# Attention core of a graph network: order of the row maximum, grouping of the score products, and a third of the subtractions on GpSimd

## The diff under test

VectorE takes the maximum of a tile ahead of the low part that stood before it in the same pass of the loop. TensorE issues the three score products of a tile in one pass instead of two. Every third low part (steps 0, 3, 6, ...) is computed on GpSimd with a semaphore of its own, so those who need a low part (the products, and the exponential that reuses its buffer) wait on two semaphores with the counts of either engine.

```diff
--- before.py
+++ after.py
@@ -2291,10 +2291,18 @@
             "scored", "most", "shift", "zeros_made", "ones_made"))
         turned_s, exp_s, hi_s, lo_s, used, evicted, tot_s = (ph.sem(x) for x in (
             "turned", "exp", "hi", "lo", "used", "evicted", "total"))
-        shift_turned, rows_s = ph.sem("shift_turned"), ph.sem("shift_rows")
+        shift_turned, rows_s, lo_pool_s = ph.sem("shift_turned"), ph.sem("shift_rows"), ph.sem("lo_pool")
         qk_in = [ph.sem(f"qk_in{k}") for k in range(SETS)]
         shift_in = [ph.sem(f"shift_in{k}") for k in range(SETS)]
         LOADS = 8
+
+        def low_on_pool(n):
+            return n % 3 == 0
+
+        def wait_low(engine, n):
+
+            engine.wait_ge(lo_s, n + 1 - (n + 3) // 3)
+            engine.wait_ge(lo_pool_s, (n + 3) // 3)
 
         def sums_at(h, c):
 
@@ -2339,6 +2347,12 @@
                 pool.wait_ge(zeros_s, SETS)
                 for k in range(SETS):
                     pool.memset(k_ones[k][HC:HC + 2, :].bitcast(F32), 1.0).then_inc(ones_s, 1)
+                for n in range(HEADS * STEPS):
+                    if low_on_pool(n):
+                        nt, m = TURNS[n % STEPS // NT][1], keys_of(n % NT)
+                        pool.wait_ge(hi_s, n + 1)
+                        pool.tensor_tensor(p_lo[n % RING][0:m, 0:nt * P], e[n % ERING][0:m, 0:nt * P],
+                                           p_hi[n % RING][0:m, 0:nt * P], ALU.subtract).then_inc(lo_pool_s, 1)
 
             @block.tensor
             def _(pe):
@@ -2384,7 +2398,7 @@
                         pe.wait_ge(v_hi_s, NT)
                         pe.wait_ge(v_lo_s, NT)
                         pe.wait_ge(v_step, 4)
-                    pe.wait_ge(lo_s, n + 1)
+                    wait_low(pe, n)
                     bank, first = sums_at(h, c)
                     if s == 0 and h * NC + c >= 2:
                         pe.wait_ge(evicted, h * NC + c - 1)
@@ -2412,10 +2426,10 @@
                     if n >= LAG:
                         products(n - LAG)
                     j, part = NT + (n + AHEAD) // 3, (n + AHEAD) % 3
-                    if j < HEADS * NT and part:
-                        if j % NT == 0 and part == 2:
+                    if j < HEADS * NT and part == 2:
+                        if j % NT == 0:
                             pe.wait_ge(rows_s, j // NT)
-                        scores(j, (0, 1) if part == 1 else (2,))
+                        scores(j, (0, 1, 2))
                     if part == 1 and j % NT == 0 and j <= HEADS * NT:
                         turn_shift(j // NT - 1)
 
@@ -2439,7 +2453,7 @@
                     m = keys_of(n % NT)
                     act.wait_ge(turned_s, n + 1)
                     if n >= ERING:
-                        act.wait_ge(lo_s, n - ERING + 1)
+                        wait_low(act, n - ERING)
                     act.activation(e[n % ERING][0:m, 0:nt * P], turned[n % 3][0:m, 0:nt * P], ACT.Exp,
                                    scale=HC ** -0.5).then_inc(exp_s, 1)
                     if n:
@@ -2516,13 +2530,13 @@
                     largest(j)
                     value_low(j)
                 for n in range(-AHEAD, HEADS * STEPS + LAG + 2):
-                    if 1 <= n <= HEADS * STEPS:
-                        second_part(n - 1)
                     j, part = NT + (n + AHEAD) // 3, (n + AHEAD) % 3
                     if part == 1 and j % NT == 0 and j <= HEADS * NT:
                         take_shift(j // NT - 1)
                     if part == 2 and j < HEADS * NT:
                         largest(j)
+                    if 1 <= n <= HEADS * STEPS and not low_on_pool(n - 1):
+                        second_part(n - 1)
                     if n >= NT + LAG + 1 and n % NT == LAG + 1:
                         g = n // NT - 1
                         evict(g // NC, g % NC)
```

## What the kernel has to compute

```python
qkv = qkv.reshape(b, s, 3, H, head_dim).transpose(2, 0, 3, 1, 4)
q, k, v = (qkv[0], qkv[1], qkv[2])
attn = jax.nn.softmax(jnp.einsum('bhqd,bhkd->bhqk', q, k) * scale, axis=-1)
out = jnp.einsum('bhqk,bhkd->bhqd', attn, v)
```

## Baseline

| | |
|---|---|
| median of three runs | 5164.28 us (5163.85 to 5169.02) |
| time of the profiled execution | 5161.71 us |
| span of the profiled execution | 5160.1 us |
| busy: TensorE / its weight loads / VectorE / ScalarE / GpSimd | 4235.1 / 3121.7 / 2468.9 / 1286.7 / 394.9 us |
| attention core within the span | about 4489 to 5063 us |
| granted TensorE clock, 4560 to 5064 us | 1.00 of full speed in every stretch read |

### Its profile

How to read it: one execution, slowest core, us unless ns; L and a number is a source line. 1 busy time by engine, 2 the same in 40 slices (tenths; PEclk the granted TensorE clock), 3 DMA queues, 4 the chain that set the end, 5 groups by cost and what they waited for, 6 DMA issues and landing times. The chain is left out here.

```text
span 5160.1 us, 80043 instructions
## 1 busy us (share of the span) xinstructions
PE 4235.1 (82%) x30415; PEld 3121.7 (60%) x30415; DVE 2468.9 (48%) x4576; ACT 1286.7 (25%) x2773; POOL 394.9 (8%) x604
## 2 busy tenths in 40 slices
PE   4775399999998599999997997877388469777778
PEld 4775255555554355555555886867288357655567
DVE  7764533333333533333334445479623733466764
ACT  2333211111110111111111221278213211155563
POOL 4663000000000000000000000000200300000000
PEclk9887699999999799999998998989699769899999
DMA  1345311111110211111111004244231214312212
GB/s 39 89 91 135 110 52 49 50 51 52 53 52 12 82 53 52 51 51 51 52 51 44 28 19 143 75 122 128 103 111 46 90 59 141 86 42 63 46 38 83
DMA packets 339374, 354.06 MB, mean 69 GB/s; under 512 B 165718, under 2 KB 287768, under 8 KB 338883
## 3 DMA queue, kind: packets, MB, share of 16 engines
q1 hardware_dynamic: 206478, 262.20, 17.5%
q0 software_dynamic: 10528, 52.71, 3.1%
q10 hardware_dynamic: 122004, 34.01, 3.0%
HBM read 271.30 MB, written 77.41 MB: 68 GB/s over the span
## 5 line engine op out<-in xcount | busy, mean ns | idle before, releaser
L819 PE MATMUL rgcn_sums<-rgcn_counts,x_part 128*128 128x512 f16 (+1 forms) x5760 | 1022.3, 339 | 5.3 <-issue 5.3
L819 PEld LDWEIGHTS rgcn_sums<-rgcn_counts,x_part 128*128 128x128 f16 x5760 | 560.9, 98 | 458.5 <-issue 7.6
L791 PE MATMUL rgcn_prod<-rgcn_w_hi,rgcn_m_hi 128*128 128x384 f16 x2160 | 706.4, 327 | 23.1 <-issue 13.6
L791 PE MATMUL rgcn_prod<-rgcn_w_lo,rgcn_m_hi 128*128 128x384 f16 x2160 | 706.2, 327 | 0.0
L791 PE MATMUL rgcn_prod<-rgcn_w_hi,rgcn_m_lo 128*128 128x384 f16 x2160 | 706.1, 327 | 0.0
L849 ACT ACTIVATE rgcn_m_hi<-rgcn_mean 128x512 f16<-128x512 f32 (+1 forms) x324 | 172.7, 551 | 1771.0 <-DVE rgcn_mean L883 1631.9
L894 DVE SCALAR_TENSOR_TENSOR rows<-rgcn_prod,rgcn_unscale,rows 128x384 f32<-128x384 f32 x360 | 221.8, 616 | 576.0 <-PE rgcn_prod L791 576.0
L883 DVE TENSOR_TENSOR rgcn_mean<-rgcn_sums,rgcn_inv 128x512 f32<-128x512 f32 (+1 forms) x288 | 161.0, 587 | 671.3 <-PE rgcn_sums L819 661.4
L204 PE MATMUL adj_acc<-adj_hot_column,adj_hot_source 128*128 128x144 f16 x4000 | 305.3, 237 | 100.7 <-ACT adj_count L360 77.6
L204 PEld LDWEIGHTS adj_acc<-adj_hot_column,adj_hot_source 128*128 128x128 f16 x4000 | 287.0, 103 | 104.8 <-issue 93.0
L791 PEld LDWEIGHTS rgcn_prod<-rgcn_w_hi,rgcn_m_hi 128*128 128x128 f16 x2160 | 211.9, 98 | 165.9 <-issue 15.6
(11 more groups left out here) (380 smaller groups left out, 7756.6 us busy)
## 6 DMA issues: line engine op xcount, KB each, us to landing
rgcn_counts<-edge_counts SPq DMA_DIRECT2D x320, 128.0 KB, 2.1
rgcn_w_raw<-L_gnn_W POOLq DMA_DIRECT2D x16, 2304.0 KB, 9.5
edge_counts<-adj_stage ACTq DMA_DIRECT2D x80, 320.0 KB
agg_counts<-all_counts SPq DMA_DIRECT2D x80, 256.0 KB, 2.6
res_none<-no_edge SPq DMA_DIRECT2D x20, 640.0 KB, 4.5
agg_counts<-all_counts SPq DMA_DIRECT2D x90, 128.0 KB, 2.0
experts_raw<-L_ffn_W SPq DMA_DIRECT2D x8, 1152.0 KB, 5.8
rgcn_counts<-edge_counts SPq DMA_DIRECT2D x160, 56.5 KB, 1.8
```

The lines of the kernel that those rows point to most:

```text
L791: last = pe.matmul(prod[h][:, 0:HD], a[k][:, f, at], b[w_k][:, f, half(h)], start=f == 0 and b is w_hi and a is m_hi, stop=f == KB - 1 and ...
L819: last = pe.matmul(sums[f][:, 0:width(c)], part[:, s, f * P:(f + 1) * P], counts[:, s % CS, 0:width(c)], start=s == 0 and part is x_hi, st ...
```

## A guess before measuring

TensorE was taken to bound next, at 4.67 - 0.98 = 3.69 us per tile. 110 x 0.98 = 108 us saved, about 15 given back: 5164 - 93 = 5071 us, range 5045 to 5115.

## Timing with the edit

Run time went down by 2.4%.

The changed kernel takes 5041.44 us (5040.68 to 5045.97, four runs) against 5165.47 us before (5163.85 to 5169.02, four runs with the three of the table above): a ratio of 0.9761, 95% interval 0.9744 to 0.9778. The median falls by 124.0 us.

What follows compares the result with a forecast made beforehand.

Steps and rivals of the forecast that it cites:

- a ring of waits: Attention core: maximum, first two score products, turned product, exponential, high part, low part, next maximum; 4.67 us per tile.
- TensorE bounds next: Attention's middle stretch: TensorE at 3.69 us per tile, VectorE needing 2.9 and ScalarE about 3.2 at most.
- the wait per tile: Weight loads before the score products wait for the maximum: 75.9 us over 77 tiles, 0.98 us off each tile.
- The 15 us given back: Attention core: about 15 us returned from the 108 us saving, for the second wait and unhidden edges.
- the second semaphore wait: Extra wait ahead of the value products; its cost shares the about 15 us given back with unhidden edges.
- edges: Unhidden edges of the attention core; their cost shares the about 15 us given back with the second wait.
- 93 us forecast: Saving on the whole kernel: 108 us less about 15 given back, so 5164 - 93 = 5071 us.
- GpSimd's subtract: Low part on idle GpSimd, once per tile: about 1.1 us for 384 columns and 1.45 for 512.
- The strongest rival: GpSimd's subtract takes some 3.8 us, value products wait for it: about 5.1 us per tile, 5210 us; slower 0.05.
- one mechanism: Attention loop broken: maximum starts when its scores end, TensorE has three steps to do, the low part goes to GpSimd.

Runs made afterwards that it cites:

- the changed kernel with the longer maximum: The changed kernel plus a useless maximum over 226 columns ahead of each maximum of the 110 tiles in the loop: 5055.74 us.

## Review

### Why the prediction was right in kind and too small

**The main cause.** The kernel got 124 us faster because a ring of waits across three engines (TensorE, ScalarE, VectorE) was cut, and 116.5 us of that are in the attention phase, from the start of the first maximum to the start of the last division. Before, VectorE ran one low part between the last score product of a tile and its maximum, and that low part had to wait for a turned product, an exponential and a high part issued just before. In the timeline of the kernel before, the last score product ends at 4706.64, the maximum starts 0.87 us later, and the next scores wait about 1 us for it:

```profile
4706.37 0.27 PE L2356 MATMUL attn_banks<-attn_k_low,attn_q_both 128*128 128x226 f32 x1
...
4707.51 1.45 DVE L2474 TENSOR_REDUCE attn_least<-attn_banks 128x1 f32<-128x1250 f32 x1
...
4709.01 0.50 PE L2354 MATMUL attn_banks<-attn_k_twice,attn_q_both 128*128 128x512 f32 x1 [1.02 <-DVE attn_least L2474]
```

Cutting the ring by reordering VectorE alone, with no work moved, gave 95.2 us of the 116.5; issuing the score products together, alone, gave 111.0; moving that one low part to GpSimd, alone, gave 95.3. A useless 0.38 us maximum ahead of each maximum in the loop added 34.8 us to the attention phase of the old kernel and 4.6 us to that of the new one.

**TensorE bounds next: right.** The prediction said that TensorE would set 3.69 us per tile, with VectorE (2.9 us) and ScalarE below. It does, at 3.56 us, busy 236.42 of 240 us, while VectorE has 188.09 / 67 tiles = 2.81 us.

**The term that was mis-sized: the wait per tile.** The prediction took 0.98 us off each tile: the 75.9 us for which the profile names the maximum as what the weight loads of the score products waited for, over 77 tiles. The tile lost 4.67 - 3.56 = 1.11 us. The 75.9 us are only 70 of the 77 waits (kernel before, 4620 to 4980 us: us, times, longest):

```profile
PEld attn_banks L2354 <- DVE attn_least L2474: 75.9, 70, 1.3
PE attn_banks L2354 <- DVE attn_least L2474: 75.0, 77, 1.1
...
PEld attn_banks L2354 <- issue: 8.3, 7, 1.2
```

The seven waits under "issue" come once per head, each about 1.2 us long, and the matmul behind such a load is put down to the maximum, 77 times in all. So they are the same wait: (75.9 + 8.3) / 77 = 1.09 us per tile, and after the change none is left in the loop. The matmul's own idle time, 75.0 us or 0.97 per tile, gives less because it starts only where the recorded 0.19 us of the last value product end; where the scores need not wait, they start 0.02 us after that product has begun. This is most of why TensorE's busy time per tile fell as well, from 3.70 us (190.10 / 240 of 4.67) to 3.51.

**The 15 us given back: too much.** They were meant for the second semaphore wait ahead of the value products and for edges. The weight loads in front of those products sat idle 45.9 us in 231 steps before and 42.9 us in 218 after, 0.20 us a step both times, so this row shows no cost of the second wait. For edges, 110 x 1.11 = 122 us were to be had and the phase gave 116.5, about 6 us less. Put together, 93 us forecast, 14 more for the wait, 9 less given back and 5 from an earlier start of the attention make 121, the difference of the two profiled spans. That earlier start is luck: executions differ there by up to 12 us and nothing was changed.

**GpSimd's subtract: right in kind, too dear.** The estimate of 1.1 us for 384 columns and 1.45 for 512, taken from additions in float32, compares with 928 and 1164 ns, and VectorE's own subtract stayed at 555 ns for 384 columns in the mean (553 before). The strongest rival, value products waiting for GpSimd, did not come: over the whole phase they waited 2.3 us behind low parts of either engine. The Trainium skill, page "SBUF — State Buffer", section "Who interferes with whom", says that a VectorE instruction with two SBUF inputs contends with a GpSimd instruction that reads SBUF. These traces agree, and show that it costs little here. GpSimd's subtract mostly runs beside the maximum, which reads PSUM. Where it meets VectorE's subtract, the one that starts later gets longer: near the end of the changed kernel VectorE's takes 0.58 to 0.59 us instead of 0.55, and in the changed kernel with the longer maximum GpSimd's takes 1.27 us instead of 0.92 where it overlaps VectorE's by half a us, which happens once per head (VectorE's row stands for two subtracts):

```profile
4566.66 1.02 DVE L2515 TENSOR_TENSOR attn_p_lo<-attn_e,attn_p_hi 128x384 f16<-128x384 f32 x2
...
4567.18 1.27 POOL L2355 TENSOR_TENSOR attn_p_lo<-attn_e,attn_p_hi 128x384 f16<-128x384 f32 x1 [2.40 <-ACT attn_p_hi L2450]
```

The Trainium skill, page "GPSIMD Engine Reference", section "Engine selection", puts two-input operations at about twice VectorE's time; here it is 928 / 555 = 1.67, for float32 less float16.

**What the prediction did not see: the three parts do the same thing.** It told them as one mechanism and gave the new order the main role. Singly they save 95.2, 111.0 and 95.3 us, together 116.5. Beside GpSimd the new order should do almost nothing: the low part that it moves is exactly the one that is no longer on VectorE, and with the order put back VectorE's instructions would differ only where a head changes. This is read from the program; that kernel was not run. Without GpSimd the order even harms the grouped scores: the two together saved 87.2 us against 111.0 for the scores alone, because the low part behind the maximum then holds up the value products ahead of the next scores (29.3 us of waits in 240). GpSimd and the new order together add 5.5 us in the phase to the grouped scores.

### What to carry to other kernels

When no engine is full and each waits for the next, follow one period round the ring and add it up. The cure is one instruction that stands in program order ahead of something it has nothing to do with, and moving it, covering it or giving it to an idle engine are substitutes whose gains do not add. Count all of the idle time in front of the engine that waits, also what the profile files under another name. The floor is the busy time of the next engine, less a little: read from a kernel that stalls it is too long (3.70 us a tile here against 3.51), mostly because the last product ahead of a wait counts with its full recorded time. Check what the moved instruction feeds: pushed behind a long operation it may close a new loop.

### What was not expected of the hardware

A useless reduction of 226 columns from PSUM took 384 ns where 1250 columns take 1452, half as much again as a straight share (0.26 us). A line through these two points, an estimate, has about 1.04 ns per column and 0.15 us for each instruction.

A float32 score product of 226 columns took 350 ns where it followed a float16 value product and 264 ns where it followed another float32 product, in all eight kernels.
